# A Mamba-2 layer with a ternary feed-forward layer: dt as rows with w_dt stationary, a fourth convolution bank, ln dt in the decay's exponent, a new order of steps

**Trace summary.** One profiled execution on the slowest core, in us unless ns is written; L12 is line 12 of the kernel. 1 busy time (PEld: TensorE's weight loads), 2 busy tenths in 40 slices (PEclk: granted clock), 3 DMA queues, 4 the chain that ended last, 5 costly groups with the idle time before them and its releaser, 6 DMA issues.

```text
span 164.7 us, 2740 instructions; the slowest of 8 cores (160.3 to 164.7 us)
## 1 busy us (share of the span) xinstructions
PE 141.1 (86%) x844; PEld 118.7 (72%) x844; DVE 123.3 (75%) x256; ACT 104.9 (64%) x195; POOL 105.4 (64%) x113
## 2 busy tenths in 40 slices
PE   2968999459987999999988989999999999777920
PEld 2746978247855778777867758788999999667910
DVE  0698335995599999899997989799598576955822
ACT  3121149837999998979964515639799892955301
POOL 7157640546608799999998996993779646433030
PEclk9996567865999999999999999999999999999995
DMA  4899700000000000000000000000000010100101
GB/s 109 200 295 334 273 12 2 0 0 0 4 0 2 0 0 6 0 0 0 0 4 0 0 2 0 4 2 0 4 0 0 21 47 0 66 0 30 38 0 66
DMA packets 3554, 6.25 MB, mean 38 GB/s; under 512 B 722, under 2 KB 2772, under 8 KB 3284
## 3 DMA queue, kind: packets, MB, share of 16 engines
q1 hardware_dynamic: 3248, 6.04, 11.8%
q10 hardware_dynamic: 292, 0.04, 0.1%
HBM read 5.03 MB, written 1.05 MB: 37 GB/s over the span
## 4 chain that ended last, share of the span: by engine, by line
PE 60%; issue 13%; DVE 12%; ACT 5%; POOL 4%; DMA 3%; DVEq 1%; POOLq 0%; SPq 0%; ACTq 0%
PE pC L1134 12%; PE pY L1215 7%; PE pZ L1145 7%; PE pT L1103 5%; PE pC L1263 5%; PE pZ L1241 5%; PE pC L1286 3%; DMA X<-x 3%; PE pE L1224 3%; PE pG L1206 3%; PE pG L1121 3%; PE pE L1173 2%; PE pE L1175 2%; DVE wx_hi L668 1%; POOL rsf L503 1%
## 5 line engine op out<-in xcount | busy, mean ns | idle before, releaser
L587 POOL TENSOR_TENSOR R<-R,bg 128x1024 f32<-128x1024 f32 x8 | 21.0, 2628 | 0.0
L690 DVE SCALAR_TENSOR_TENSOR acc<-pC,colp,acc 128x510 f32<-128x510 f32 (+2 forms) x26 | 17.7, 738 | 2.0 <-ACT xbc L980 1.9
L1263 PE MATMUL pC<-wz_hi,w_t 128*128 128x256 f32 x64 | 16.4, 292 | 2.8 <-DVE wz_lo L891 1.4
L551 POOL TENSOR_TENSOR acc<-acc,xbc 128x511 f32<-128x511 f32 x10 | 14.0, 1416 | 5.6 <-DVE acc L690 5.6
L1215 PEld LDWEIGHTS pY<-xdt,R 128*128 128x128 f32 x128 | 15.3, 192 | 1.2 <-issue 1.0
L1263 PE MATMUL pC<-wz_lo,w_t 128*128 128x256 f32 x64 | 15.7, 282 | 0.0
L1286 PE MATMUL pC<-w_t,uTh 128*128 128x256 f32 x64 | 15.5, 282 | 0.0
L1286 PE MATMUL pC<-w_t,uTl 128*128 128x256 f32 x64 | 15.4, 281 | 0.0
L1020 ACT ACTIVATE R<-pE 128x512 f32<-128x512 f32 x16 | 9.6, 600 | 8.9 <-PE pE L1175 8.8
L1215 PE MATMUL pY<-xdt,R 128*128 128x64 f32 x128 | 15.2, 272 | 0.0
L1134 PE MATMUL pC<-uTh,wx_hi 128*128 128x512 f32 x24 | 12.2, 507 | 3.2 <-DVE uTl L673 1.6
(11 more groups left out here) (164 smaller groups left out, 446.8 us busy)
## 6 DMA issues: line engine op xcount, KB each, us to landing
w_f<-w SPq DMA_DIRECT2D x2, 1024.0 KB, 14.1
X<-x SPq DMA_DIRECT2D x4, 256.0 KB, 7.4
out<-acc SPq DMA_DIRECT2D x8, 128.0 KB, 2.3
wx_f<-w_x SPq DMA_DIRECT2D x2, 384.0 KB, 7.2
wz_f<-w_z SPq DMA_DIRECT2D x1, 512.0 KB, 8.7
wout_f<-w_out SPq DMA_DIRECT2D x1, 512.0 KB, 13.4
b2f<-b ACTq DMA_DIRECT2D x2, 1.0 KB
colp<-cols ACTq DMA_DIRECT2D x1, 27.0 KB, 3.4
```

The source lines that it names most:

```text
L551: nc.gpsimd.tensor_tensor(acc[q % RING][:, 1:L], acc[q % RING][:, 1:L], xbc[q // CH][:, q % CH, 1:L], ALU.add).then_inc(tap1_added, 1)
L587: nc.gpsimd.tensor_tensor(Rt, Rt, bg[t % J][:, 1, :].unsqueeze(1).to_broadcast([P, NH, P]), ALU.mult).then_inc(mix_ready, 1)
L690: nc.vector.scalar_tensor_tensor(acc[q % RING][:, tap:L], pC[q % BANKS][:, 0:L - tap], colp[:, w:w + 1], acc[q % RING][:, tap:L], ALU.mult ...
L1263: last = nc.tensor.matmul(pF[q % 2][:, c2 * HALF:(c2 + 1) * HALF], w1_t[:, c, m * P:(m + 1) * P], part[n % 2][:, c, :], start=(c, k) == (0 ...
```

**Old kernel.**

| | us |
|---|---|
| three runs | 165.89, 167.47, 169.23 (median 167.47) |
| the profiled execution | 166.39, its span on the slowest core 164.7 |
| busy in that span: TensorE, VectorE, ScalarE, GpSimd | 141.1, 123.3, 104.9, 105.4 |

**Task.**

```python
def _mamba2(x, ...):
    zxbcdt = x @ in_proj_w.T                       # 256 -> 512 (z) + 768 (xBC) + 8 (dt)
    xBC = silu(conv4(xBC) + conv_b)                # causal, 4 taps, by channel
    xs, B, C = split(xBC, [512, 128, 128])         # xs: 8 heads of 64
    dt = softplus(dt + dt_bias)                    # one value for a token and a head
    dA = exp(-dt * exp(A_log))
    S  = dA_t * S + (xs_t * dt_t) B_t              # scan over 512 tokens
    y  = S C_t + D * xs
    y  = rmsnorm(y * silu(z)) * norm_w
    return y @ out_proj_w.T

h = layernorm(x);  x = x + layernorm(h + mamba2(h))
h = layernorm(x);  x = x + layernorm(gelu(h @ ternary(W1).T + b1) @ ternary(W2).T + b2)
```

**Change tried.** The step sizes are computed as rows: w_dt, padded to 128 columns, is the stationary operand and 512 tokens stream past it ("dt in", four matmuls for a sequence instead of sixteen with 16 columns each); ScalarE copies the sixteen rows out of PSUM, and four small transposes for a sequence bring them back to one token on a partition ("dt"). The bank of "intra" (pY) serves as a fourth bank for convolution block 3. The product of x with dt on VectorE ("x dt") is gone: ln dt is formed (a floor, ScalarE's Ln, four copies on GpSimd) and is added to the sums in "head sums" with a second matmul, so that the exponential of "decay" contains the factor dt. The copies of x rotate through three buffers instead of two. ORDER is new for all engines.

```diff
-CONSTS = 12
+CONSTS = 13
 FAR = -2.0 ** 100
 RING = 6
 BANKS = 3
+CONV_BANK = (0, 1, 2, 3, 0, 1, 2, 0, 1, 2, 0, 1)
 POOL_TAPS = range(0, 10)
 OUTS = 4
+XTOKS = 3
+DT_MIN = 1e-37
 D_MODEL = 256
 D_STATE = 128
 SP_STEPS = 16
@@ -26,82 +29,81 @@
...
-    ("uT lo", 1), ("ln1", 2), ("ln1", 3), ("u", 2), ("u", 3), ("tap1", 11), ("warm", 6), ("w hi", 2), ("uT lo", 2),
...
-    ("softplus", 8), ("softplus", 9), ("sum exps", 0), ("conv in", 0), ("tap0", 2), ("w lo", 1), ("z silu", 0),
-    ("dt", 0), ("softplus", 10), ("softplus", 11), ("softplus", 12), ("softplus", 13), ("softplus", 14),
-    ("softplus", 15), ("dt", 1), ("uT", 2), ("add tap1", 10), ("wdt lo", 0), ("conv in", 1), ("tap0", 3),
-    ("x state", 7), ("tap1", 3), ("step decay", 0), ("silu", 0), ("silu", 1), ("ln1 pow", 2), ("x state", 3),
-    ("uT", 3), ("ln1 pow", 3), ("dt", 2), ("dt", 3), ("z", 0), ("diff lhs", 0), ("taps", 0), ("split sums", 0),
-    ("w lo", 2), ("wout scale", 0), ("wout lo", 0), ("conv in", 2), ("add tap1", 0), ("add tap1", 1), ("tap0", 4),
-    ("taps", 1), ("w1", 0), ("sums", 0), ("b2", 0), ("diff rhs", 0), ("z silu", 1), ("tap1", 4), ("scale state", 7),
-    ("scale state", 0), ("add tap1", 2), ("add tap1", 3), ("head sums", 0), ("x state", 0), ("silu", 2),
...
-    ("up", 10), ("mix", 7), ("up", 11), ("y", 6), ("gate hi", 3), ("gate hi", 4), ("u2", 0), ("gate square", 4),
-    ("gate", 6), ("down", 8), ("down", 9), ("u2T hi", 0), ("B G copy", 7), ("hidden lo v", 1), ("down", 10),
-    ("down", 11), ("gate mean", 2), ("inter decay", 7), ("gate lo", 6), ("decay", 14), ("gate hi", 5), ("u2T", 3),
-    ("attn out", 2), ("ln2 pow", 2), ("gate square", 5), ("x dt", 7), ("u2T lo", 1), ("ffn pow", 0),
...
+    ("new state", 3), ("warm", 0), ("warm", 1), ("ln1", 0), ("wdt hi", 0), ("uT hi", 0), ("a log", 0), ("warm", 2),
+    ("uT", 0), ("uT", 1), ("u", 0), ("ln1", 1), ("uT lo", 0), ("u", 1), ("uT hi", 1), ("warm", 3), ("ln1 pow", 0),
+    ("tap1", 10), ("w hi", 0), ("inter decay", 4), ("warm", 4), ("uT lo", 1), ("conv in", 0), ("conv in", 1),
+    ("conv in", 2), ("uT", 2), ("tap1", 11), ("w hi", 1), ("w hi", 2), ("new state", 7), ("dt in", 0),
+    ("conv in", 3), ("conv in", 4), ("ln1 pow", 1), ("add inter", 0), ("w lo", 0), ("ln1", 2), ("ln1", 3), ("u", 2),
+    ("taps", 0), ("uT", 3), ("tap1", 0), ("conv in", 5), ("tap0", 0), ("tap0", 1), ("uT lo", 2), ("u", 3),
+    ("abs sums", 0), ("tap1", 1), ("dt in", 1), ("tap1", 2), ("tap0", 2), ("w lo", 1), ("uT lo", 3), ("dt", 0),
+    ("dt", 1), ("uT hi", 2), ("abs sum", 0), ("taps", 1), ("inter", 0), ("inter", 4), ("softplus", 0),
+    ("softplus", 1), ("tap0", 3), ("uT hi", 3), ("softplus", 2), ("softplus", 3), ("taps", 2), ("warm", 5),
+    ("warm", 6), ("softplus", 4), ("softplus", 5), ("z", 0), ("softplus", 6), ("softplus", 7), ("ln1 pow", 2),
+    ("ln1 pow", 3), ("softplus", 8), ("softplus", 9), ("softplus", 10), ("softplus", 11), ("softplus", 12),
+    ("softplus", 13), ("softplus", 14), ("softplus", 15), ("dt floor", 0), ("dt copy", 0), ("tap1", 3),
+    ("step decay", 0), ("w1", 0), ("tap0", 4), ("conv in", 6), ("wdt lo", 0), ("add inter", 4), ("dt copy", 1),
+    ("tap1", 4), ("wout hi", 0), ("tap1", 5), ("x state", 7), ("x state", 3), ("store", 1), ("tap0", 5),
+    ("softplus exp", 0), ("z silu", 0), ("taps", 3), ("z", 1), ("conv in", 7), ("z", 2), ("abs sums", 1),
+    ("abs sum", 1), ("split sums", 0), ("w lo", 2), ("scale state", 7), ("sums", 0), ("z silu", 1), ("warm", 7),
+    ("silu", 0), ("silu", 1), ("z", 3), ("log dt", 0), ("tap1", 6), ("dt decay", 0), ("split sums", 1),
...
+    ("conv in", 8), ("z", 4), ("mask", 0), ("tap1", 8), ("add tap1", 0), ("add tap1", 1), ("add tap1", 2),
+    ("z silu", 4), ("wout lo", 0), ("diff lhs", 0), ("add tap1", 3), ("log dt rows", 0), ("head sums", 0),
+    ("conv in", 9), ("head sums", 1), ("z", 5), ("diff", 0), ("silu", 4), ("silu", 5), ("z silu", 5),
+    ("conv in", 10), ("xT", 0), ("add tap1", 4), ("add tap1", 5), ("B and G", 0), ("add tap1", 6), ("diff rhs", 0),
+    ("add tap1", 7), ("mix", 0), ("x state", 0), ("skip", 0), ("skip", 1), ("diff", 1), ("mix", 1),
+    ("scale state", 0), ("taps", 4), ("add tap1", 8), ("x state", 1), ("decay", 0), ("add inter", 1), ("state", 3),
...
+    ("B G copy", 6), ("decay", 10), ("decay", 11), ("x token", 6), ("u2T", 3), ("down", 8), ("y", 3),
+    ("new state", 4), ("decay", 12), ("gate", 3), ("down", 9), ("gate pow", 2), ("gate hi", 3), ("gate hi", 4),
...
-        wdt = sb("wdt", [P, KM, 2 * NH], F32R)
+        wdt = sb("wdt", [P, KM, P], F32R)
...
-        xtok = [sb(f"xtok{j}", [P, DI]) for j in range(J)]
+        xtok = [sb(f"xtok{j}", [P, DI]) for j in range(XTOKS)]
+        lnd4 = sb("lnd4", [P, B, P // RB, RB])
         bg = [sb(f"bg{j}", [P, 2, P]) for j in range(J)]
-        xdt = [sb(f"xdt{j}", [P, DI]) for j in range(J)]
+        dtT = [xtok[b][0:2 * NH, :] for b in range(B)]
...
+        def conv_bank(q):
+            return (*pC, pY)[CONV_BANK[q]]
+
+        def bank_user(q):
+
+            return max((p for p in range(q) if CONV_BANK[p] == CONV_BANK[q]), default=-1)
...
-        pE_users = {"diff": lambda i: (exp_half, i + 1),
+        pE_users = {"dt in": lambda b: (dtT_ready, b + 1), "diff": lambda i: (exp_half, i + 1),
...
+            def log_dt_rows(_):
+
+                pool.wait_ge(ln_dt, 1)
+                for a in range(P // RB):
+                    nc.gpsimd.tensor_scalar(lnd4[:, :, a, :], sp[:, 2].rearrange("p (b i) h -> p b (i h)", b=B),
+                                            float(a < 2), 0.0, ALU.mult, ALU.add).then_inc(lnd4_ready, 1)
...
-                            acc[q % RING][:, tap:L], pC[q % BANKS][:, 0:L - tap], colp[:, w:w + 1],
+                            acc[q % RING][:, tap:L], conv_bank(q)[:, 0:L - tap], colp[:, w:w + 1],
...
-                    dve.wait_ge(dt_ps, UN)
+                    dve.wait_ge(dt_ps, B)
...
+            def floor_dt(_):
+                dve.wait_ge(sp_step, SP_STEPS)
+                nc.vector.tensor_scalar(sp[:, 1], dts[:], DT_MIN, None, ALU.max).then_inc(dt_floor, 1)
...
-            def x_dt(t):
-                dve.wait_ge(xtok_ready, t + 1)
-                dve.wait_ge(sp_step, SP_STEPS)
-                need(dve, intra_ps, t - 1)
-                nc.vector.tensor_tensor(by_head(xdt[t % J][:]), by_head(xtok[t % J][:]), per_head(dts[:, t, :]),
-                                        ALU.mult).then_inc(xdt_ready, 1)
...
+            def dt_copy(b):
+                act.wait_ge(dtT_ps, b + 1)
+                nc.scalar.copy(dtT[b], pE[0:2 * NH, :]).then_inc(dtT_ready, 1)
...
+            def log_dt(_):
+                act.wait_ge(dt_floor, 1)
+                nc.scalar.activation(sp[:, 2], sp[:, 1], ACT.Ln).then_inc(ln_dt, 1)
...
             def x_token(t):
                 act.wait_ge(xT_ps, t + 1)
-                need(act, xdt_ready, t - 1)
-                need(act, xd_ready, t - 1)
-                need(act, xst_ready, states(t - 1) if t else 0)
-                nc.scalar.copy(xtok[t % J][:], pT[:]).then_inc(xtok_ready, 1)
+                act.wait_ge(dt_ps, B)
+                need(act, intra_ps, t - XTOKS + 1)
+                need(act, xd_ready, t - XTOKS + 1)
+                need(act, xst_ready, states(t - XTOKS + 1) if t >= XTOKS else 0)
...
-            def dt(n):
-                pe.wait_ge(uTl_ready, n + 1)
+            def dt_in(b):
+                pe.wait_ge(uTl_ready, 2 * b + 2)
                 pe.wait_ge(wdt_ready, 1)
-                for t in tiles(n):
-                    for c in range(KM):
-                        for part in (uTh, uTl):
-                            last = nc.tensor.matmul(pG[:, t * 2 * NH:(t + 1) * 2 * NH], part[:, c, t * P:(t + 1) * P],
-                                                    wdt[:, c, :], start=c == 0 and part is uTh,
-                                                    stop=c == KM - 1 and part is uTl)
+                after_last_user(pe, pE_users, ("dt in", b))
+                for c in range(KM):
+                    for part in (uTh, uTl):
+                        last = nc.tensor.matmul(pE[:], wdt[:, c, :], part[:, c, b * L:(b + 1) * L],
+                                                start=c == 0 and part is uTh, stop=c == KM - 1 and part is uTl)
+                last.then_inc(dtT_ps, 1)
+
+            def dt(b):
+                pe.wait_ge(dtT_ready, b + 1)
+                for i in range(TB):
+                    t = b * TB + i
+                    last = nc.tensor.matmul(pG[:, t * 2 * NH:(t + 1) * 2 * NH], dtT[b][:, i * P:(i + 1) * P],
+                                            ident[0:2 * NH, 0:2 * NH], is_transpose=True, start=True, stop=True)
                 last.then_inc(dt_ps, 1)
 
             def conv_in(q):
...
             def conv_in(q):
                 b, m = divmod(q, CH)
                 pe.wait_ge(uTl_ready, 2 * b + 2)
                 pe.wait_ge(wlo_ready, m // 3 + 1)
-                need(pe, taps_done, q - BANKS + 1)
```

(16 more changed lines are left out.)

**After the run.** Run time went down by 6.2%.

The kernel after takes 156.7 us (median of four runs from 155.95 to 157.54) against 167.47 us before: ratio 0.938, 95% interval 0.933 to 0.944.

A forecast was written before the change was run, and what follows sets the result against it. TensorE was taken to set the pace from about 54 us until the last unit. Gains of 3, 2, 1 and 1 us less a 2 us charge summed to -5 us: 162.5 us, range 157.5 to 168.5.

The forecast's parts named there:

- Idle time ahead of the scan filled by work that waits for nothing: TensorE, 27 to 38 us: convolutions and z steps put ahead of the softplus fill 3 of 4.05 us idle.
- A clock that stays up: TensorE, 27 to 38 us, granted clock 0.66 before: stays up longer because the engine stays fed, gaining 2 us.
- dt as rows: Step sizes on TensorE: 32 matmuls of 309 ns become 8 of 512 columns, gaining 1 us net of transposes.
- x dt off VectorE: Beside TensorE from 54 us: 8.2 us less VectorE work, off the path, gaining about 1 us in stalls.
- A charge of 2 us for the later dt and the Ln: Ahead of the head sums: dt waits for six convolutions and a copy, plus Ln and GpSimd copies; costs 2 us.
- No net change in the tail: Last 20 us, TensorE busy 10.70, a chain of small steps: no net change expected.
- The strongest way to slower: Late dt delays GpSimd's differences and mixes; tail down projections wait behind unit 3's transposes: 3 to 4 us more, about 171 us.

**Why the prediction was wrong.**

The direction was right: TensorE sets the pace from 54 us on, and the gain was to come from an earlier entry into that stretch. The time, 156.7 us instead of 162.5 us, lies below the range, since the gain was 10.8 us and not 5.

The main cause of the outcome is the order of the list: it lets TensorE do convolutions and z steps while VectorE makes the softplus, and without it the parts give nothing. By 54 us 108 of the 120 matmuls of convolutions and z had begun (median of the cores) instead of 78. With the new order and none of the three parts the kernel took 161.2 and 162.5 us, and 165.1 us in a third run: about 5 of the 10.8 us by the times, 3.2 of 8.6 us by the median of the cores' spans. With all parts and a version of the old order the spans were those of the kernel before (median 162.5 against 162.2 us). The rest, some 5 us, is what the parts give once the order is there, and most of it, about 4 us, comes from the product of x with dt taken off VectorE.

Step by step, the forecast's terms against what was measured:

- *Idle time ahead of the scan filled by work that waits for nothing: 3 us.* Right in kind; that the size fits is partly luck. From 27 to 38 us TensorE's idle time fell as forecast, from 4.05 to 0.95 us on core 0, but over the first 54 us only from 11.5 to 9.8 us (medians of the cores). With the order alone the median span fell by 3.2 us, and its trace shows three pieces: 2.4 us less idle time before 54 us, 2.0 us more from 54 to 110 us, where TensorE now waited for VectorE, and 2.3 us less behind 110 us, which the forecast did not have. This includes the step that dt now waits for more convolutions.
- *A clock that stays up: 2 us.* About right, by argument; no run separates it. The time is that of the slowest core, and before, cores with a granted clock of 0.913 to 0.915 took 164 to 167 us, those at 0.951 to 0.954 took 160 to 163 us. After, the lowest clock was 0.961. Between the medians of the times and of the spans over the cores lay 5.3 us before, 3.0 us after and about 2.6 us with the order alone, so a narrower spread gave 2 to 3 us. But a higher clock by itself need not pay: with all parts in the old order it was 1.00 from 13 to 27 us on core 0 (0.63 before) and TensorE just waited more.
- *dt as rows: 1 us; the fourth bank was counted with the idle time.* About right: with dt as columns the median span rose by 1.7 us, with three banks and dt ahead of the block that waits by 0.7 us; the two together made 1.3 us (157.9 against 159.2 us, both with x dt on VectorE).
- *x dt off VectorE: 1 us.* This is the step that failed, the term that was most mis-sized. With the products put back (and the Ln gone), and none of them placed where it blocks others, the median span rose by 4.1 us, the time from 156.7 to about 161.0 us. I read VectorE's slack off the kernel before, where from 54 to 70 us TensorE was busy 16.00 of 16 us beside it and no wait for VectorE showed. But TensorE was catching up there on convolutions and z that it had not done before the scan: on core 0 they were 40 of its 83 matmuls in that stretch. Once these lay ahead of the scan, TensorE ran only at the pace of the scan's own chain, and that goes through VectorE: with the products it stood 3.7 us from 54 to 110 us for VectorE's results, without them 0.8 us. The order alone, with the products, shows likewise 3.9 us against 1.9 us before.
- *A charge of 2 us for the later dt and the Ln.* The delay is there. The first "diff" matmul came at 48.8 us (median of cores) against 46.5 us with the product put back and no Ln, and 40.6 us in the kernel before. But little of it was paid: TensorE had other work meanwhile, and of its first 54 us it stood 9.8 us (median of the cores), against 9.1 us with the product put back and no Ln. The Ln costs ScalarE two table loads, one ahead of it and one back to Silu, of 1283 ns each in the trace. The Trainium skill, "ScalarE activation tables: per-element evaluation and per-set limits", section "What a function is on this engine", says that two functions in different sets are one table load of 1283 ns apart; the trace agrees.
- *No net change in the tail.* Right for the last unit alone: from its first "up" matmul to the end were 15.9 us before (from 148.77 of 164.7) and 16.6 us after (from 138.60 of 155.2). The strongest way to slower, transposes of unit 3 ahead of the down projections of unit 2, did not show as a longer tail beyond that. But TensorE's idle time behind 110 us fell from 10.2 to 7.8 us (medians of the cores), with the order alone to 7.9 us, so the order gave some 2 us there that the forecast put at nothing.

So three terms make the miss: VectorE's relief (1 us forecast, 4 us measured, the price of the Ln already taken off), a charge of 2 us that was mostly hidden by the work moved ahead, and the tail (nothing forecast, some 2 us less idle time). These pieces overlap and do not add up exactly. What holds the clock below the upper level in the first 20 us of the kernel before is not settled. The narrow matmuls of dt have a share in the low clock, but a small one: put back in the new order, they were followed on four cores by a granted clock of 0.50 to 0.55 from 28 to 30 us, where the kernel after had 1.00 on all eight, yet over whole executions the cores' clocks were still 0.959 to 0.990.

The steps of the parts were put into the lists by hand, so the losses measured are upper bounds of what each part is worth in the new order, and a better place could make them smaller; in the same way the parts might give more in the old order than the nothing measured. One place was bad enough to show: a product for the last tile, ahead of steps that did not need it, held VectorE for 4.28 us, and moving it alone took the median span from 163.7 to 157.9 us.

**What to carry to other kernels.**

Count how much work that waits for nothing the pacing engine has done when a serial stage ends; if it is little, the order is the first thing to change; here the local savings paid only after that. An engine's slack must be read against what the pacing engine will be doing after the change: beside a backlog that the same change takes away, slack is no sign that the engine is off the path. When a step of an in-order list waits, ask what stands behind it: a convolution bank too few cost 6.3 us where dt stood behind the wait, and 0.7 us where it stood ahead.

**What the runs showed of the hardware that was not expected.**

One and the same VectorE product took 0.68 us or up to four times as long, and the slow ones ran beside GpSimd operations. These are rows of VectorE's timeline in the kernel with the products of x with dt put back on VectorE (the first two together, 2.86 and 1.44 us, then a later one):

```profile
51.22 4.30 DVE L822 TENSOR_TENSOR xdt<-xtok,dts 128x512 f32<-128x512 f32 x2
...
74.28 0.68 DVE L822 TENSOR_TENSOR xdt<-xtok,dts 128x512 f32<-128x512 f32 x1
```

and GpSimd's at the first place:

```profile
50.41 3.12 POOL L602 TENSOR_TENSOR R<-R,bg 128x1024 f32<-128x1024 f32 x1 [3.39 <-ACT R L1048]
53.49 1.49 POOL L585 TENSOR_TENSOR wout_f<-xtok,dtdec 128x512 f32<-128x512 f32 x1
```

The first product ends at 54.08 us, 0.55 us behind the first of these, the second at 55.52 us, 0.54 us behind the second. All eight cores show the 4.30 us. The Trainium skill, "SBUF — State Buffer", section "SBUF: two separate sides", says that a VectorE operation with two SBUF inputs and a GpSimd operation that reads SBUF share one port pair, which the one that starts first holds for its whole instruction; these rows agree. The product removed is of this kind: the eight of them took 8.7 us there and 8.2 us in the kernel before, where eight times 0.68 us would be 5.4 us.
